# Cross-attention and ternary feed-forward layer on one core: the first batch reordered, the k norm made by columns, six probability buffers, and the weight loads of the attention moved to SyncE's queue

## The diff under test

- First batch: the statistics of all 24 chunks are now sums of squares on ScalarE (the eight maxima on VectorE are gone); they are reduced in 11 groups rather than 7; all 24 high halves stay on ScalarE and all low halves on VectorE, but statistics, splits, raw loads and stores stand at other places between the q and k tiles. The scales of the last-context-key part no longer come in one step with those of the v weights.
- k norm: in place of a row norm spread over 512 columns (square root on ScalarE, reciprocal of 128x512 on VectorE), four columns of norms are made, their inverse root by GpSimd's `pow`, refined by one Newton step, put on the diagonals of four 128x128 blocks, and spread by four matmuls with ones. The q norm and the layer norm also take `pow` on GpSimd for the Sqrt on ScalarE.
- Buffers: one ring of 12 blocks, 6 for exponentials (8 before) and 6 for probabilities (4 before).
- Weight loads of the core: from ScalarE's queue to SyncE's, among the transposes, most of them as two halves of 512 KB issued ahead of two successive transposes.
- Heads of batches 1 to 3: the load of chunk 1 of the image k weight stands ahead of the ternary transpose, the store of the transposed ternary weight behind the loads of chunk 2; the addition of the output bias stands between k tiles.

```diff
-        buf = sb("buf", [P, 8, 512], F32)
+        ring = sb("ring", [P, 12, 512], F32)
+        buf = ring[:, 0:8, :]
         bufa = buf[:, 0:4, :]
         bufb = buf[:, 4:8, :]
         pt = sb("pt", [P, 2, 2 * NT, S], F16)
-        wide = sb("wide", [P, 4, 512], F32)
-        p16 = wide[:, :, :].bitcast(F16)
-        rtmp = wide[:, 1:4, :]
+        wide = ring[:, 8:12, :]
+        diag = wide[:, 1, :]
...
+        RING = 6
+
+        def exps(n):
+            return ring[:, n % RING, :]
+
+        def probs(n):
+            return ring[:, RING + n % RING, :].bitcast(F16)
...
-                  (WK, 2, 0), (WKI, 2, 1), (WV, 2, 4), (WVI, 2, 5),
-                  (WK, 3, 2), (WKI, 3, 3), (WV, 3, 4), (WVI, 3, 5),
-                  (WV, 0, 0), (WVI, 0, 1), (WO, 0, 4), (WO, 1, 5),
-                  (WV, 1, 2), (WVI, 1, 3), (WO, 2, 4), (WO, 3, 5)]
-        SPLIT_FREE = {4: 4, 5: 8, 6: 12, 7: 16, 8: 20, 9: 20, 12: 24, 13: 24, 16: 28, 17: 28, 20: 32, 21: 32}
-        AFTER_Q = [[2], [3, 4], [5], [6, 7]]
-        AFTER_K = [[8, 9, 10, 11], [12, 13, 14, 15], [16, 17, 18, 19], [20, 21, 22, 23]]
...
+        STAT_GROUPS = [[(WQ, 0), (WQ, 1)], [(WQ, 2), (WQ, 3)], [(WK, c) for c in range(NC)], [(WKI, 0), (WKI, 1)],
+                       [(WKI, 2), (WKI, 3)], [(WV, 2), (WVI, 2)], [(WV, 3), (WVI, 3)], [(WO, 0), (WO, 1)],
+                       [(WV, 0), (WVI, 0)], [(WO, 2), (WO, 3)], [(WV, 1), (WVI, 1)]]
+        G_Q01, G_Q23, G_K, G_KI01, G_KI23, G_V2, G_V3, G_O01, G_V0, G_O23, G_V1 = range(11)
+        GROUP_OF = {e: g for g, es in enumerate(STAT_GROUPS) for e in es}
...
+                sp.wait_ge(s_qk, 32 * b + 16)
+                load(WKI, 1)
                 sp.wait_ge(s_tern, 2 * b)
                 sp.dma_start_transpose(f_turned.rearrange("p (m r) -> p m r", r=P), f_tern).then_inc(s_ttr, 16)
-                sp.wait_ge(s_qk, 32 * b + 16)
-                load(WKI, 1)
-                sp.wait_ge(s_ttr, 16 * b)
-                sp.dma_start(ffn_t[w, :, :], f_turned).then_inc(s_tst, 16)
                 sp.wait_ge(s_qk, 32 * b + 20)
                 load(WK, 2)
                 load(WKI, 2)
+                sp.wait_ge(s_ttr, 16 * b)
+                sp.dma_start(ffn_t[w, :, :], f_turned).then_inc(s_tst, 16)
                 sp.wait_ge(s_qk, 32 * b + 24)
...
+            def weights(b, u):
+
+                if u == 0:
+                    if b == 0:
+                        for t in (0, 1):
+                            sp.wait_ge(s_wst[t], 16 * [e[2] for e in SPLITS].count(t))
+                    sp.wait_ge(s_v, 16 * b + 4)
+                    load(WV, 2)
+                    load(WVI, 2)
+                if u == 5:
+                    if b == 0:
+                        for t in (2, 3):
+                            sp.wait_ge(s_wst[t], 16 * [e[2] for e in SPLITS].count(t))
+                    sp.wait_ge(s_v, 16 * b + 8)
+                if u == 12:
+                    sp.wait_ge(s_v, 16 * b + 12)
+                if u == 28:
+                    sp.wait_ge(s_v, 16 * b + 16)
+                for u0, w0, c0, w1, c1 in ((5, WV, 3, WVI, 3), (12, WO, 0, WO, 1), (28, WO, 2, WO, 3)):
+                    if u0 <= u < u0 + 2:
+                        load_half(w0, c0, u - u0)
+                    if u0 + 2 <= u < u0 + 4:
+                        load_half(w1, c1, u - u0 - 2)
+                if b < NB - 1:
+                    if u == 44:
+                        sp.wait_ge(s_op, 16 * b + 4)
+                    if u == 60:
+                        sp.wait_ge(s_op, 16 * b + 8)
+                    for u0, c in ((44, 0), (60, 1)):
+                        if u0 <= u < u0 + 2:
+                            load_half(WQ, c, u - u0)
...
                     sp.wait_ge(s_plo, n + 1)
-                    sp.dma_start_transpose(pt[:, h % 2, :, i * P:(i + 1) * P], p16[:, n % 4, :])\
+                    sp.dma_start_transpose(pt[:, h % 2, :, i * P:(i + 1) * P], probs(n))\
                       .then_inc(s_pt[n % 8], 16)
...
+            def statistics(g):
+                c0, c1 = group_cols(g)
+                pool.wait_ge(s_ast, sum(len(es) for es in STAT_GROUPS[:g + 1]))
+                pool.partition_all_reduce(astat[:, c0:c1], stat[:, c0:c1], P, RADD).then_inc(s_arq, 1)
+
+            def layernorm_root(b):
+
+                pool.wait_ge(s_lvar, b + 1)
+                pool.tensor_tensor(lnr[:, 1, :], lnag[:, :, 1], minus_half[:, :], ALU.pow).then_inc(s_sql, 1)
+
+            def norm_root(r, count):
+
+                pool.wait_ge(s_ssr, count)
+                pool.tensor_tensor(r[:, 1, :], r[:, 0, :], minus_half[:, :], ALU.pow).then_inc(s_sqn, 1)
...
+                        if n >= RING:
+                            pool.wait_ge(s_pt[(n - RING) % 8], 16 * ((n - RING) // 8 + 1))
+                        pool.tensor_scalar(probs(n)[:, N_IMG:S], exps(n)[:, N_IMG:S], srec[:, n % 8, 1:2], SP_,
                                            ALU.mult, ALU.mult).then_inc(s_pht, 1)
...
-                    split_high(0)
-                    split_high(1)
                     act.wait_ge(s_scq, 1)
                 else:
-                    act.wait_ge(s_plo, NU * b)
+                    act.wait_ge(s_pv, H * b)
...
+                    if b == 0 and j == 3:
+                        split_high(WQ, 2)
+                        square_sum(WK, 2)
+                        square_sum(WK, 3)
+                    if b == 0 and j == 7:
+                        split_high(WQ, 3)
+                        square_sum(WKI, 0)
+                        square_sum(WKI, 1)
+                    if b == 0 and j == 11:
+                        split_high(WK, 0)
+                        split_high(WKI, 0)
+                        square_sum(WKI, 2)
+                        square_sum(WKI, 3)
                 if b == 0:
+                    split_high(WK, 1)
+                    split_high(WKI, 1)
                     square_sum(WV, 2)
                     square_sum(WVI, 2)
...
                 act.wait_ge(s_sck, b + 1)
                 for j in range(H):
                     k_tile(b, j)
-                    if j == 7:
-                        act.wait_ge(s_ssr, 2 * b + 1)
-                        act.activation(rq[:, 1, :], rq[:, 0, :], ACT.Sqrt).then_inc(s_sqn, 1)
-                    if b == 0:
-                        if j == 5:
-                            square_sum(WV, 3)
-                            square_sum(WVI, 3)
-                        if j == 9:
-                            square_sum(WV, 0)
-                            square_sum(WVI, 0)
-                        if j == 11:
-                            square_sum(WO, 0)
-                            square_sum(WO, 1)
-                        if j == 15:
-                            square_sum(WV, 1)
-                            square_sum(WVI, 1)
-                            square_sum(WO, 2)
-                            square_sum(WO, 3)
-                        if j % HC == HC - 1:
-                            for n in AFTER_K[j // HC]:
-                                split_high(n)
-                act.wait_ge(s_ssr, 2 * b + 2)
-                act.activation(rtmp[:, 1, :], rtmp[:, 0, :], ACT.Sqrt).then_inc(s_sqn, 1)
-
-            def load(w, c):
-
-                j, _ = PLACE[w, c]
-                act.dma_start(ws[:, j], w_split[w, c].rearrange("p a (k n) -> p a k n", k=NK)).then_inc(s_wl[j], 16)
-
-            def weights(b, s):
-
-                if s == 3:
-                    if b == 0:
-                        for t in range(6):
-                            act.wait_ge(s_wst[t], 16 * [e[2] for e in SPLITS].count(t))
-                    act.wait_ge(s_v, 16 * b + 4)
-                    load(WV, 2)
-                    load(WVI, 2)
-                if s == 10:
-                    act.wait_ge(s_v, 16 * b + 8)
-                    load(WV, 3)
-                    load(WVI, 3)
-                if s == 17:
-                    act.wait_ge(s_v, 16 * b + 12)
-                    load(WO, 0)
-                    load(WO, 1)
-                if s == 33:
-                    act.wait_ge(s_v, 16 * b + 16)
-                    load(WO, 2)
-                    load(WO, 3)
-                if s == 50 and b < NB - 1:
-                    act.wait_ge(s_op, 16 * b + 4)
-                    load(WQ, 0)
-                if s == 66 and b < NB - 1:
-                    act.wait_ge(s_op, 16 * b + 8)
-                    load(WQ, 1)
+                    if b == 0 and j == 3:
+                        for e in ((WK, 2), (WKI, 2), (WV, 2), (WVI, 2)):
+                            split_high(*e)
+                        square_sum(WV, 3)
+                        square_sum(WVI, 3)
+                    if b == 0 and j == 7:
+                        for e in ((WK, 3), (WKI, 3), (WV, 3), (WVI, 3)):
+                            split_high(*e)
+                        square_sum(WO, 0)
+                        square_sum(WO, 1)
+                    if b == 0 and j == 11:
```

(136 more changed lines are left out.)

278 lines of the change are left out of this document (137 added, 141 removed).

## The computation

```python
def xattn(x, context):                       # x, context: (4, 512, 512)
    img_ctx, txt_ctx = context[:, :257], context[:, 257:]
    q     = rms_norm(x @ q_w + q_b, nq_s)                 # norm over all 2048 columns, then 16 heads of 128
    k_txt = rms_norm(txt_ctx @ k_w + k_b, nkt_s);   v_txt = txt_ctx @ v_w + v_b
    k_img = rms_norm(img_ctx @ ki_w + ki_b, nki_s); v_img = img_ctx @ vi_w + vi_b
    out = sdpa(q, k_txt, v_txt) + sdpa(q, k_img, v_img)   # softmax of each group by itself
    return out @ o_w + o_b
x = x + xattn(layernorm(x), ctx)
x = x + bitlinear(silu(bitlinear(n, w1)) * bitlinear(n, w3), w2)   # n = layernorm(x); ternary weights, 1408 wide
```

## Baseline

| what | us |
|---|---|
| median of 3 runs (lowest, highest) | 1524.51 (1521.91, 1525.73) |
| the profiled execution's own time | 1511.81 |
| its span in the profile | 1510.0 |
| TensorE busy (matmuls) | 1242.2 (82%) |
| VectorE busy | 1120.5 (74%) |
| ScalarE busy | 923.5 (61%) |
| GpSimd busy | 494.1 (33%) |
| mean granted TensorE clock, share of full speed | 0.931 |

### Its profile

One profiled execution on the slowest core, in us unless ns is written; L12 is line 12 of the kernel. 1 busy time (PEld: TensorE's weight loads), 2 busy tenths in 40 slices (PEclk: granted clock), 3 DMA queues, 4 the chain that ended last, 5 costly groups with the idle time before them and its releaser, 6 DMA issues.

```text
span 1510.0 us, 22397 instructions
## 1 busy us (share of the span) xinstructions
PE 1242.2 (82%) x6431; PEld 630.3 (42%) x6447; DVE 1120.5 (74%) x2965; ACT 923.5 (61%) x2080; POOL 494.1 (33%) x1002
## 2 busy tenths in 40 slices
PE   2867349889996997899969879899888888978887
PEld 1335214334444743343548323334574333434443
DVE  4887667889766587898664858895836787958885
ACT  4469836767365665674556646764754675737774
POOL 0221103445322143452221434541313344524442
PEclk9988779999998998999989989999989898999999
DMA  9256757788665548887645497877364878760000
GB/s 356 119 212 250 270 215 173 158 180 153 152 211 151 204 131 177 160 174 160 226 131 216 116 181 151 179 138 224 108 240 126 171 145 144 133 238 37 33 30 35
DMA packets 343424, 249.60 MB, mean 165 GB/s; under 512 B 290673, under 2 KB 307697, under 8 KB 328210
## 3 DMA queue, kind: packets, MB, share of 16 engines
q1 hardware_dynamic: 337576, 208.37, 53.5%
q10 hardware_dynamic: 5738, 39.92, 8.5%
HBM read 138.91 MB, written 36.86 MB: 116 GB/s over the span
## 4 chain that ended last, share of the span: by engine, by line
PE 25%; DVE 22%; issue 15%; DMA 13%; ACT 8%; POOL 3%; DVEq 0%; POOLq 0%; ACTq 0%; SPq 0%
DMA pt<-wide 13%; PE psum L1720 8%; PE psum L1722 7%; PE psum L1721 7%; DVE wide L1556 5%; ACT buf L1036 4%; DVE buf L1540 2%; POOL snmax L772 2%; DVE qt L1664 2%; DVE qt L1635 1%; PE psum L1936 1%; DVE qt L1662 1%; DVE rob L1401 1%; DVE xres L1510 1%; DVE smax L1540 1%
## 5 line engine op out<-in xcount | busy, mean ns | idle before, releaser
L1036 ACT ACTIVATE buf<-buf,snmax 128x257 f32<-128x257 f32 (+1 forms) x512 | 254.6, 499 | 95.5 <-POOL snmax L772 95.4
L1720 PE MATMUL psum<-xc,ws 128*128 128x255 f16 (+2 forms) x768 | 243.4, 317 | 81.1 <-issue 35.9
L1721 PE MATMUL psum<-xc,ws 128*128 128x255 f16 (+2 forms) x768 | 243.4, 317 | 0.0
L1722 PE MATMUL psum<-xc,ws 128*128 128x255 f16 (+2 forms) x768 | 243.2, 317 | 0.0
L1540 DVE CUSTOM_DVE_ANT_0 buf<-psum,rob,rq 128x257 f32<-128x257 f32 (+1 forms) x512 | 224.9, 476 | 1.5 <-PE psum L1722 1.5
L1556 DVE SCALAR_TENSOR_TENSOR wide<-buf,srp,wide 128x257 f16<-128x257 f32 (+1 forms) x512 | 223.3, 479 | 0.4 <-ACT wide L1046 0.3
L1046 ACT ACTIVATE wide<-buf,srp 128x257 f16<-128x257 f32 x256 | 128.1, 500 | 98.3 <-DMA pt<-wide 98.0
L782 POOL TENSOR_SCALAR wide<-buf,srec 128x255 f16<-128x255 f32 x256 | 138.8, 542 | 149.7 <-DMA pt<-wide 129.6
L772 POOL TENSOR_SCALAR snmax<-smax 128x2 f32<-128x2 f32 x256 | 82.8, 324 | 215.4 <-DVE smax L1540 211.7
L1720 PE MATMUL psum<-kt,qt 128*128 128x512 f16 x256 | 101.7, 397 | 54.1 <-DVE smax L1540 53.0
L1720 PEld LDWEIGHTS psum<-xc,ws 128*128 128x128 f16 x768 | 77.7, 101 | 123.9 <-issue 78.7
(11 more groups left out here) (266 smaller groups left out, 2717.4 us busy)
## 6 DMA issues: line engine op xcount, KB each, us to landing
ws<-w_split SPq DMA_DIRECT2D x42, 1024.0 KB, 6.6
ws<-w_split ACTq DMA_DIRECT2D x38, 1024.0 KB, 6.2
w_split<-ws SPq DMA_DIRECT2D x16, 1024.0 KB, 5.0
w_split<-pt SPq DMA_DIRECT2D x8, 1024.0 KB, 11.0
vt<-in_L_ffn_w_dram SPq DMA_DIRECT2D x8, 704.0 KB, 9.2
ffn_t<-vt SPq DMA_DIRECT2D x3, 1408.0 KB, 7.3
qt<-in_L_xattn_q_w_dram SPq DMA_DIRECT2D x8, 512.0 KB, 9.5
vt<-in_ctx_dram SPq DMA_DIRECT2D x4, 1024.0 KB, 6.0
```

The costliest lines, as they stand in the source:

```text
L1036: e = act.activation(buf[:, n % 8, c0:c1], buf[:, n % 8, c0:c1], ACT.Exp, bias=snmax[:, n % 8, k:k + 1], accum_out=ssum[:, n % 8, k:k + 1])
L1720: pe.matmul(dst, lh, rh, start=first, stop=False)
L1721: pe.matmul(dst, lh, rl, start=False, stop=False)
L1722: return pe.matmul(dst, ll, rh, start=False, stop=last)
```

## Expected

TensorE, 82% busy, was taken to stand idle for others, so closing idle stretches gives the gain: 28 + 27 + 8 + 20 = 83 us off 1524.5, some 1442. With new waits the likeliest was 1450 us, range 1420 to 1490.

## On the chip

New time over old: 0.8834, so faster.

The kernel after the change takes 1345.74 us (median of 4 runs, 1345.23 to 1348.93) beside 1524.36 us for the kernel before on the same chip: a ratio of 0.8834, 95% interval 0.8816 to 0.8852. The kernel before is the less steady of the two: beside the later experiments its medians on other chips were 1516.18 and 1497.43 us, so a few us of any one of its stages are not to be trusted.

A forecast was written before the change was run, and what follows sets the result against it.

The forecast's parts named there:

- four places where time would go: Whole kernel: first head 28 us, heads of batches 1 to 3 27, norm 8, cores 20; 83 us off in sum.
- 5 us a core, 20 in all: Four cores: two more probability buffers and halved loads cut TensorE's idle time and ScalarE's waits for transposes, 20 us off.
- First head, 28 us forecast: After the first k tiles: value tiles freed from a 39.7 us wait, splits earlier, ScalarE works 15 us more; 28 us off.
- 27 us forecast for the order of the loads: Heads of batches 1 to 3: second image k chunk loaded ahead of the ternary transpose; 9 us each off waits of about 12.
- 6 for the norm: k norm: the 3.35 us reciprocal goes, a GpSimd step, diagonals and second matmul come in; 2 us a batch, 8 in all.
- A part will turn into new waits: Whole kernel: part of the 83 us comes back as new waits, so likeliest 1450 us instead of some 1442.
- The way to a slower kernel, put at 1540 us: Loads ahead of transposes delay them 25 us a core, ScalarE's statistics eat the first head's gain; about 1540 us; slower 0.04.

## Afterwards

### Why the prediction was wrong

The prediction was 1450 us with a range of 1420 to 1490; the kernel took 1345.7 us. The direction was right, and three of the four places where time would go; the largest of them, the cores, was missed by a factor of five, and the reason given for the first head was wrong.

**The main cause of the outcome: in the cores, transposes that landed late beside weight loads on another DMA queue, with only four probability buffers to ride over them.** The slowest of each core took 11.8 to 13.5 us to land, where the median was 3.2 us; after the change the slowest took 7.4 us. The four cores give 105.3 of the 162.9 us by which the profiled spans differ. With the old buffers alone put back the new kernel took 1366.4 us, with the old load queue alone 1378.4 us, with both 1434.2 us, against 1345.7: together 88.5 us, 35 more than the sum of the two. The three ran on one chip, and the 1345.7 us were not measured beside them; by ratios to the kernel before on the same chip it is 95 us, 33 more than the sum. Each part covers much of what the other would save, so neither, undone alone, shows what the pair is worth. In the core of batch 1 no transpose took longer than 7.2 us with the old buffers alone put back, and up to 15.2 us with the old queue alone: the queue sets how late they land, the buffers how much of it is felt. With the loads on SyncE's queue but in whole chunks the kernel took 1345.4 us, with the same cores within 1 us: it is the queue that counts, not the halving. The four cores of the kernel with both put back still sum to 20.3 us less than those of the kernel before (626.4 and 646.7 us, half of it in the last core); that was not isolated, and medians of the kernel before differed by 27 us from chip to chip.

**The step that failed: 5 us a core, 20 in all.** It took the 16.7 us in which TensorE idles in the core of batch 1 for all that was to be had, and then cut it because VectorE's 135.7 us lay close under TensorE's 142.3. Two things were wrong with that. TensorE's busy time held its slow matmuls: in the core of batch 1, for one matmul more, it fell by 9.5 us when the mean clock rose from 0.94 to 1.00. So the idle stretches cost twice, once as idle time and once as matmuls at the lower clock behind them: the 25.9 us that this core lost are 16.4 us of idle time and 9.5 us of busy time. The granted clock moves between levels of 1.2 and 2.4 GHz; in the score matmuls of the kernel before, one 128x512 product took 379 ns in the median and 634 ns at most, and after the change 390 ns at most. And VectorE's 135.7 us were counted over a window that went 10 us beyond the scores; over the scores it works 132.2 us before and 129.0 after. The floor was therefore near 129 us on both engines: TensorE's matmuls of this core take 129.3 us at full clock, VectorE's work 129.0 us, and the core came down to 132.9 us. Which of the two holds it there was not isolated. In the core of batch 0, which went from 159.0 to 142.2 us, it is TensorE, busy for 141.8 us.

**First head, 28 us forecast, 38.2 measured, and the reason was wrong.** The forecast hung on the 39.7 us wait of TensorE for the step behind all weight scales. With that order put back in the new kernel the first scores came at 183.5 us, exactly as without it: there the wait, 26.7 us long, hid another of 25.9 us, for the split of the first v chunk, and the trace gave the wait to whichever ended last. What the order alone was worth in the kernel before, no run shows. The 38.2 us come from three places: the first q tile starts 9.1 us earlier (33.8 to 24.7 us), the q and k tiles take 16.5 us less (130.1 to 113.6), and the stretch behind them 12.6 us less (57.8 to 45.2). In the q and k tiles the new kernel has ScalarE busy 108.4 of 113.6 us, where it had been busy 86.1 of 130.1; ahead of one split of the kernel before it idled for 17.4 us in one piece while VectorE was at work 19.8 of 20 us:

```profile
60.00:80.00 20.00, 8.10 (x46) 4.46 (x44) 19.76 (x23) 3.23 (x3) 1.24 (x2) 0.76 0.01 5
```

VectorE made four of its eight maxima of whole chunks there, 2.27 us each, right ahead of the scale that this split needed; the scale is ready at 76.7 us and the split starts at 76.8:

```profile
73.71 2.27 DVE L1226 TENSOR_REDUCE stat<-wide 128x1 f32<-128x2048 f32 x1
...
76.51 0.18 DVE L1241 RECIPROCAL sw<-uw 128x4 f32<-128x4 f32 x1
...
76.77 2.00 ACT L861 ACTIVATE ws<-kt,sw 128x2048 f16<-128x2048 f32 x1 [17.40 <-issue]
```

Giving these eight statistics to ScalarE was counted in the prediction as a cost of 15 us; it took the same work off the engine that others waited for. That this is the main cause of the 16.5 us is read from the traces and was not isolated by a run. What a run showed is that ScalarE, after the change, sets only part of the length: with 18.2 us less ScalarE work in the first head the head was 6.8 us shorter.

**Heads of batches 1 to 3, 27 us forecast for the order of the loads and 6 for the norm, 19.5 measured together.** The mechanism was right, for the order: TensorE's wait at the second image k chunk, in batch 1, fell from 11.7 to 4.6 us, and with the old order put back it was 12.1 us again. It did not go, since now the next chunks queue behind the ternary transpose; in the chain of the kernel after the transpose holds SyncE's queue for 6.6 us, and then comes the load:

```profile
419.41 6.60 SPq L661
426.05 5.77 DMA ws<-w_split
431.82 3.99 issue
```

The q and k tiles became 6.4, 7.7 and 7.7 us shorter, 21.8 in all, and that is the size of the term. The norm gave nothing: from the last k tile to the first scores it was 9.8 us in batch 1 and is 10.5 us, although a 3.35 us reciprocal is gone; GpSimd's step of 1.02 us, the diagonals and the second matmul take its place. With the old order put back the heads lost 45.3 us: 21.5 us in the q and k tiles, which is the size of the term, and 23.8 us behind the last k tile. For that second part the traces suggest that the burst of k tiles behind the long wait left GpSimd's casts behind (the last one starts 5.6 us after the last k tile in batch 1, 1.4 us with the new order), since these now share GpSimd with the bias additions and with a step of the q norm that starts only after 8 to 10 us of idle time; no run isolates it.

**"A part will turn into new waits", 8 us, did not come.** What was waited for in the cores went without a successor: the waits for a free probability buffer fell from 98.0 us on ScalarE and 129.6 us on GpSimd to under 1 us, and TensorE and VectorE are now both busy for 97% of the core of batch 1.

**The way to a slower kernel, put at 1540 us.** It did not come: with the loads ahead of them in one queue the transposes landed sooner, not 25 us a core later. The figure is not the sum of its parts either: 25 us more in each of four cores and nothing gained in the first head, with the other two terms kept, give 1524.5 - 27 - 8 + 100, about 1590 us.

### What to carry to other kernels

A stall on a transfer in an otherwise full stretch should be priced as the idle time plus what the lower TensorE clock behind it costs. The floor to hold it against is the other engines' work in exactly that stretch and TensorE's own work at full clock; its busy time as measured is no floor while its clock is below 1. Where small-packet transposes run beside bulk loads, try both in one queue before adding buffers (with four buffers, and the loads in halves, that was worth 67.8 us here), and undo both together when asking what they are worth. A wait names the releaser that came last: before pricing it, look for what else would have held the same instruction.

### What was not expected of the hardware

Two 1 MB loads on ScalarE's queue stretched transposes on SyncE's queue from a median of 3.2 us to 12.0 us (15.2 us in one run with the old queue), while the same loads in the transposes' own queue left them at 7.3 us at most in halves and 9.9 us whole (all in the core of batch 1) and that core at 132.9 us. The issue of a transpose by SyncE is stretched with it: 1.23 us in the median, up to 6.38 us in the kernel before and 3.33 us after. SyncE's own issue of the 1.4 MB ternary transpose held its queue for 6.6 us, where the transpose of one unit takes it 1.23 us. On GpSimd the `pow` of the q norm, 1.05 us long, starts after 8.05 us of idle time for which the profile shows no releaser; what it waits for stays open.
